# First-node loads, bias, one-hots and row shares rearranged in a two-layer graph network kernel

**Profile.** One profiled execution on the slowest core, in us unless ns is written; L12 is line 12 of the kernel. 1 busy time (PEld: TensorE's weight loads), 2 busy tenths in 40 slices (PEclk: granted clock), 3 DMA queues, 4 the chain that ended last, 5 costly groups with the idle time before them and its releaser, 6 DMA issues.

```text
span 807.6 us, 22915 instructions
## 1 busy us (share of the span) xinstructions
PE 720.7 (89%) x5841; PEld 692.6 (86%) x5841; DVE 667.2 (83%) x1025; ACT 591.5 (73%) x1923; POOL 593.6 (74%) x631
## 2 busy tenths in 40 slices
PE   0489889999999999999979999999889989989896
PEld 0479888889999999999968999899889989989885
DVE  7868888889889889889548888888888888888881
ACT  8788676777877877878467777777777777777661
POOL 7777777677777777777747777777777777777773
PEclk9999999999999999999989999999999999999998
DMA  7422223223233223223222222222222222222221
GB/s 237 128 54 74 72 77 84 62 77 84 72 79 81 73 77 85 73 75 84 76 61 57 57 62 59 59 62 62 60 61 60 58 59 65 60 58 62 59 60 46
DMA packets 50810, 58.82 MB, mean 73 GB/s; under 512 B 14076, under 2 KB 39664, under 8 KB 50672
## 3 DMA queue, kind: packets, MB, share of 16 engines
q0 software_dynamic: 19968, 40.93, 19.8%
q1 hardware_dynamic: 28512, 15.60, 6.6%
q10 hardware_dynamic: 2192, 0.73, 0.4%
HBM read 46.08 MB, written 4.84 MB: 63 GB/s over the span
## 4 chain that ended last, share of the span: by engine, by line
PE 32%; issue 18%; DVE 16%; POOL 15%; SPq 6%; DMA 3%; ACT 3%; DVEq 3%; ACTq 2%; POOLq 0%
POOL gathered L401 15%; PE gather_ps L1021 13%; DVE source_onehot L746 10%; PE window_ps L976 8%; PE edge_ps L1021 5%; SPq L300 4%; DMA gathered<-rows,slot_index 3%; DVEq L717 2%; PE block_ps L1076 2%; DVE sums L728 2%; PE other_block_ps L1036 2%; SPq L303 1%; ACT select L520 1%; ACT select L512 1%; ACTq L300 1%
## 5 line engine op out<-in xcount | busy, mean ns | idle before, releaser
L401 POOL DMA_INDIRECT gathered<-rows,slot_index x608 | 575.2, 946 | 198.7 <-issue 172.3
L746 DVE TENSOR_TENSOR source_onehot<-other_block_ps,constants_sb 128x1664 fp32r<-128x1664 f32 (+1 forms) x276 | 497.5, 1817 | 38.3 <-PE other_block_ps L1036 22.4
L520 ACT ACTIVATE select<-select,weight,minus_weight 128x96 f32<-128x96 f32 x766 | 301.4, 457 | 86.0 <-issue 60.5
L1021 PE MATMUL gather_ps<-parts,source_onehot 128*128 128x256 f32 x2300 | 304.2, 285 | 8.6 <-DVE source_onehot L746 8.6
L1021 PEld LDWEIGHTS gather_ps<-parts,source_onehot 128*128 128x128 f32 x2300 | 278.9, 188 | 9.9 <-DVE source_onehot L746 9.9
L512 ACT ACTIVATE select<-constants_sb,key 128x96 f32<-128x96 f32 x766 | 226.5, 364 | 16.7 <-issue 16.7
L976 PE MATMUL window_ps<-select,gathered 128*128 128x96 f32 x1492 | 199.3, 276 | 20.0 <-DMA gathered<-rows,slot_index 13.7
L976 PEld LDWEIGHTS window_ps<-select,gathered 128*128 128x128 f32 x1492 | 184.6, 193 | 26.6 <-issue 12.1
L1021 PE MATMUL edge_ps<-parts,source_onehot 128*128 128x256 f32 x1150 | 157.2, 288 | 7.0 <-DVE parts L765 2.7
L1021 PEld LDWEIGHTS edge_ps<-parts,source_onehot 128*128 128x128 f32 x1150 | 142.1, 190 | 14.3 <-DVE source_onehot L746 10.3
L728 DVE TENSOR_TENSOR sums<-sums,window_ps 128x96 f32 x392 | 98.2, 251 | 63.0 <-DVE sums L728 31.3
(11 more groups left out here) (94 smaller groups left out, 231.2 us busy)
## 6 DMA issues: line engine op xcount, KB each, us to landing
rowwise_rows<-rows SPq DMA_DIRECT2D x1536, 0.5 KB
act_rows<-rows ACTq DMA_DIRECT2D x1024, 0.5 KB
gathered<-rows,slot_index POOLq DMA_INDIRECT x608, 2.6
sums<-zeros SPq DMA_DIRECT2D x24, 256.0 KB
x_sb<-x_blocks SPq DMA_DIRECT2D x5, 320.0 KB, 5.6
rows<-h_rows SPq DMA_DIRECT2D x5, 320.0 KB, 2.8
rows<-h_rows SPq DMA_DIRECT2D x24, 64.0 KB
out_rows<-h_rows SPq DMA_DIRECT2D x24, 64.0 KB
```

The lines of the kernel that those rows point to most:

```text
L401: nc.gpsimd.indirect_dma_start(out=gathered[:, s, k, :], out_offset=None, in_=rows[l], in_offset=bass.IndirectOffsetOnAxis(ap=slot_index[: ...
L520: last = nc.scalar.activation(select[:, s, k, :], select[:, s, k, :], ACT.Relu, bias=weight[:, ds(g * GROUP + k, 1)], scale=minus_weight[: ...
L746: nc.vector.tensor_tensor(source_onehot[:, blocks, :], sources_ps[:, None, k * P:(k + 1) * P].to_broadcast([P, count, P]), node_id[:, bloc ...
L1021: last = nc.tensor.matmul(gather_ps[q // len(HALVES)][:, 0:PARTS * F], source_onehot[:, b, :], parts[l][:, b, :, :].rearrange("p q f -> p ...
```

**Old kernel.**

| | before |
|---|---|
| time, median of 3 (lowest to highest) | 811.39 us (810.45 to 813.66) |
| profiled execution: its time, its span | 809.4 us, 807.6 us |
| TensorE busy, granted clock | 720.7 us (89%), 0.990 |
| VectorE busy | 667.2 us (83%) |
| ScalarE busy | 591.5 us (73%) |
| GpSimd busy | 593.6 us (74%), 608 gathers of 946 ns (L401) |
| software DMA queue q0 | 40.93 MB, 19.8% |
| hardware DMA queue q1 | 15.60 MB in 28,512 packets, 6.6% |
| clears of the sums by SP (`sums<-zeros`) | 24 of 256 KB |
| single rows by SP, by ScalarE | 1536, 1024 of 0.5 KB |
| TensorE busy from 300 to 404 us | 102.2 of 104 us |

**Computes.**

```python
h  = jnp.maximum(_layernorm(x), 0.0)
ew = (edge_weight - edge_weight.min()) / (edge_weight.max() - edge_weight.min() + 1e-08)
def conv(h, W, root, bias):
    m = sum((edge_type == r)[:, None] * (h[src] @ W[r]) for r in range(4)) * ew[:, None]
    return jax.ops.segment_sum(m, dst, num_segments=3125) + h @ root + bias
out = x + conv(jax.nn.relu(conv(h, W1, root1, b1)), W2, root2, b2)
```

**Modification.**

- VectorE loads the eight first nodes of a lap with one multi-value load, near the end of the lap before, straight from `base_sb`; the packed table `first_nodes` and its division and remainder go away.
- The addition of layer 1's bias to `x` moves from the laps of layer 0 to two wide additions before layer 1's first window. The irregularity test spreads over laps 8 to 18.
- Layer 1's first source columns, spread and two one-hot pieces move ahead of layer 0's last result and of the branch round the general path; TensorE's 24 and 12 idle transposes before layer 1 go away, and 12 are put in each layer ahead of its last window.
- SP issues 36 rows a lap in layer 0 and 38 in layer 1 (32 before); row laps are spread anew, with a seventh in layer 1. SP clears the sums four blocks at a time, and loads the flag before its last wait.
- ScalarE loads its row starts while it waits for a slot. TensorE's general path becomes a loop.

```diff
-ROWWISE_LAPS = (4, 8, 12, 16, 20, 24)
-ROWWISE_PER_LAP = 32
+ROWWISE_LAPS = ((4, 7, 11, 14, 17, 21), (4, 7, 11, 14, 17, 21, 24))
+ROWWISE_PER_LAP = (36, 38)
+CLEARED_BLOCKS = 4
+ACT_ROWS_PER_GROUP = 6
...
-        def if_irregular(eng):
+        def flag_value(eng):
             eng.wait_ge(flag_ready, 1)
-            return eng.If(eng.value_load(irregular_flag[0:1, 0:1], min_val=0, max_val=1) != 0)
+            return eng.value_load(irregular_flag[0:1, 0:1], min_val=0, max_val=1)
+        def if_irregular(eng):
+            return eng.If(flag_value(eng) != 0)
...
+        def clears_so_far(b):
+            return (b + 1) // CLEARED_BLOCKS
...
-                if fin is regular_finish[0]:
-                    sp.dma_start(sums_of[:, :, ds(b * P, P)], zeros[:, :].rearrange("p (r n) -> p r n", r=R)
+                if fin is regular_finish[0] and (b + 1) % CLEARED_BLOCKS == 0:
+                    first = b + 1 - CLEARED_BLOCKS
+                    sp.dma_start(sums_of[:, :, first * P:(b + 1) * P],
+                                 zeros[:, None, 0:CLEARED_BLOCKS * P].to_broadcast([P, R, CLEARED_BLOCKS * P])
                                  ).then_inc(fin["sums_released"], 16)
...
+                flag = flag_value(sp) if fin is regular_finish[l] else None
                 sp.wait_ge(fin["stored"], 16 * BLOCKS)
+                return flag
...
+            def load_starts(l, lap):
+                if lap >= ACT_ROWS_FROM and loaded[l] < P * len(ACT_ROW_LAPS) and len(starts) < ACT_ROWS_PER_GROUP:
+                    starts.extend(row_starts(mybir.EngineType.Activation, act_row_index, loaded[l] // P, loaded[l] % P,
+                                             INDEX_RUN))
+                    loaded[l] += INDEX_RUN
...
-                    if not starts:
-                        starts.extend(row_starts(mybir.EngineType.Activation, act_row_index, i, p, INDEX_RUN))
...
             def replace_index(l, g, s):
+                load_starts(l, g // SLOTS)
                 act.wait_ge(windows_summed[l], g - SLOTS + 1)
...
-            def bias_own_rows(b):
-                nc.vector.tensor_tensor(x_sb[:, b * F:(b + 1) * F], x_sb[:, b * F:(b + 1) * F], b_sb[1][:, :], ALU.add
-                                        ).then_inc(x_biased, 1)
-            def window_cols(g):
-                both = dve.value_load(first_nodes[0:1, ds(g, 1)], min_val=0, max_val=NODE_UNIT * N_NODES - 1)
-                return [both % NODE_UNIT, both // NODE_UNIT]
+            def bias_own_rows(blocks):
+                own = x_sb[:, blocks.start * F:blocks.stop * F].rearrange("p (b f) -> p b f", f=F)
+                nc.vector.tensor_tensor(own, own, b_sb[1][:, None, :].to_broadcast([P, blocks.stop - blocks.start, F]),
+                                        ALU.add).then_inc(x_biased, 1)
+            def window_cols(lap):
+                windows = slice(lap * SLOTS * PER, min((lap + 1) * SLOTS, GROUPS) * PER)
+                _, firsts = nc.values_load_multi_w_load_instructions(
+                    base_sb[0:1, windows], engines=[mybir.EngineType.DVE], min_val=0, max_val=N_NODES - 1, ...)
+                return list(firsts)
...
+            def next_firsts(lap):
+                firsts[:] = firsts[-2:] + window_cols(lap) if lap > 0 else window_cols(lap)
+                firsts_from[0] = lap * SLOTS * PER - (PER if lap > 0 else 0)
...
-                if MATMUL_FROM[l] == 0:
-                    for q in range(PIECES - 1):
+                    for q in range(len(HALVES), PIECES - 1):
+                        if q == len(HALVES):
+                            dve.wait_ge(params_loaded, 96)
+                            bias_own_rows(HALVES[0])
                         build_piece(l, 0, q)
-                if l == 1:
-                    dve.wait_ge(regular_finish[0]["sums_released"], 16 * LAST)
+                    bias_own_rows(HALVES[1])
+                    dve.wait_ge(regular_finish[0]["sums_released"], 16 * clears_so_far(LAST - 1))
...
                     piece(lap + 1, 4)
-                    add_window(l, g + 3, 3, 1, after)
+                    next_firsts(lap + 1)
+                    add_window(l, g + 3, 3, 1)
...
                 result_block(l, fin, LAST - 1, other_block_ps)
+                if l == 0:
+                    for q in range(len(HALVES)):
+                        build_piece(1, 0, q)
                 result_block(l, fin, LAST, turned_ps)
...
-                    pe.wait_ge(regular_finish[0]["staged"], BLOCKS)
+                    pe.wait_ge(regular_finish[0]["staged"], BLOCKS - 1)
...
-                if matmul_lap(l, 0):
-                    if l == 1:
-                        staged(0, regular_finish[0], LAST - 2)
-                        fill_in(FILL)
-                    spread_sources(l, 0)
-                    if l == 1:
-                        fill_in(FILL // 2)
...
                 sum_group(l, GROUPS - 2, 0, LAPS)
+                staged(l, fin, LAST - 2)
+                fill_in(FILL // 2)
                 sum_last_window(l)
...
                 relations(l, fin, LAST, turned_ps)
+                if l == 0:
+                    spread_sources(1, 0)
                 with if_irregular(pe):
...
-                    for b in range(BLOCKS):
-                        turn_rows(l, fin, b)
-                        multiply_block(l, fin, b, (edge_added, (l + 1) * FULL_TILES * BLOCKS))
+                    with pe.Fori(0, BLOCKS) as b:
+                        pe.wait_ge(again_taken, b + l * BLOCKS + 1)
...
                         staged(l, fin, b)
```

More of the change, by code:

```diff
@@ L105, in gnn_kernel @@
         base_sb = sb("base_sb", [P, WINDOWS], i32)
-        first_nodes = sb("first_nodes", [P, GROUPS], i32)
         ew_sb = sb("ew_sb", [P, TILES])
@@ L141, in gnn_kernel @@
         gathered = sb("gathered", [P, SLOTS, GROUP, F])
-        rowwise_index = sb("rowwise_index", [len(ROWWISE_LAPS), P], i32)
+        rowwise_index = sb("rowwise_index", [len(ROWWISE_LAPS[1]), P], i32)
         rowwise_rows = sb("rowwise_rows", [P, 2, F])
@@ L153, in gnn_kernel @@
         edge_select = sb("edge_select", [P, BCOLS])
+        again_rows = sb("again_rows", [P, F])
         window_ps = [ps(f"window_ps{k}") for k in range(2)]
@@ L187, in gnn_kernel @@
         act_rows_fetched = [[sem(f"act_rows_fetched{l}_{i}") for i in range(len(ACT_ROW_LAPS))] for l in range(2)]
-        rowwise_gathered = [[sem(f"rowwise_gathered{l}_{i}") for i in range(len(ROWWISE_LAPS))] for l in range(2)]
+        rowwise_gathered = [[sem(f"rowwise_gathered{l}_{i}") for i in range(len(ROWWISE_LAPS[l]))] for l in range(2)]
         std_set = sem("std_set")
@@ L236, in gnn_kernel @@
         edge_added = sem("edge_added")
+        again_taken = sem("again_taken")
         def finish_sems(tag):
@@ L246, in gnn_kernel @@
         block = ctx.enter_context(nc.Block())
+        def flag_value(eng):
+            eng.wait_ge(flag_ready, 1)
+            return eng.value_load(irregular_flag[0:1, 0:1], min_val=0, max_val=1)
         def if_irregular(eng):
-            eng.wait_ge(flag_ready, 1)
-            return eng.If(eng.value_load(irregular_flag[0:1, 0:1], min_val=0, max_val=1) != 0)
+            return eng.If(flag_value(eng) != 0)
         LAST = BLOCKS - 1
         SPLIT_LATER = LAPS - 3
-        NODE_UNIT = N_NODES
-        assert NODE_UNIT * N_NODES <= 1 << 24 and PER == 2
+        assert PER == 2
         LAST_TILES = FULL_TILES - (GROUPS - 1) * GROUP
@@ L287, in rowwise, with rowwise_so_far @@
         def rowwise(l, lap, s):
-            return s == 0 and lap in ROWWISE_LAPS
+            return s == 0 and lap in ROWWISE_LAPS[l]
         def row_by_act(l, lap, s):
             return s == 0 and lap in ACT_ROW_LAPS
-        def rowwise_so_far(lap):
-            return sum(before <= lap for before in ROWWISE_LAPS + ACT_ROW_LAPS)
+        def rowwise_so_far(l, lap):
+            return sum(before <= lap for before in ROWWISE_LAPS[l] + ACT_ROW_LAPS)
         def fetch_row(eng, l, start, table, buffer, p, done):
@@ L308, in rowwise_buffer @@
         def rowwise_buffer(l, i):
-            return (l * len(ROWWISE_LAPS) + i) % 2
+            return (l * len(ROWWISE_LAPS[0]) + i) % 2
+        def clears_so_far(b):
+            return (b + 1) // CLEARED_BLOCKS
         def raw_tile(t):
@@ L341, in gather_rowwise @@
                 values = []
-                for row in range(first, min(first + count, P * len(ROWWISE_LAPS))):
+                for row in range(first, min(first + count, P * len(ROWWISE_LAPS[l]))):
                     i, p = row // P, row % P
@@ L346, in gather_rowwise @@
                         if i >= 2:
-                            sp.wait_ge(windows_summed[l], ROWWISE_LAPS[i - 2] * SLOTS + 1)
+                            sp.wait_ge(windows_summed[l], ROWWISE_LAPS[l][i - 2] * SLOTS + 1)
                         elif l == 1:
-                            sp.wait_ge(windows_summed[0], ROWWISE_LAPS[i - 2 + len(ROWWISE_LAPS)] * SLOTS + 1)
```

(117 more changed lines are left out.)

**After the run.** Run time went up by 5.4%.

The changed kernel takes 854.95 us (854.55 to 855.87) against 810.92 us for the kernel before on the same chip: ratio 1.0539, 95% interval 1.0511 to 1.0567. The profiled execution took 854.7 us, its span is 852.9 us.

A forecast was written before the change was run, and what follows sets the result against it. The prediction took GpSimd's row gathers to bound the kernel. Its terms, -3.0 - 1.25 + 2.2 - 0.6 - 0.3 = -2.95 us, led from 811.39 to 808.4 us, expected between 804.6 and 812.4.

The forecast's parts named there:

- the seventh row lap: Layer 1: one more row lap takes one gather off GpSimd's list, a gain of 1.25 us.
- spread evenly: Layer 0: evenly spread row laps, with fewer first-node loads and no bias additions, give back 3 of 3.6 us GpSimd waiting.
- the handover: Layer 0 to layer 1: the clear ahead of the last store grows to 1 MB, charged as 2.2 us lost.
- the tail: End of the kernel: last eight products gain 0.6 us from filled idle time, the earlier flag read about 0.3.
- The other side that was named: Fill-ins cost TensorE 1.1 us, larger clear 2.7, layer 0 waits stay: about 814 us; chance of slower 0.07.
- fewer loads of first nodes and no bias additions in its laps: Layer 0: one first-node load a lap for four, bias additions gone, row laps spread evenly: 3.0 us less GpSimd waiting.
- the flag read earlier: End of the kernel: reading the flag ahead of the final wait gains about 0.3 us.
- TensorE's earlier start: Start of layer 1: TensorE starts some 5 us sooner, which buys almost nothing because GpSimd is saturated.

**Why the prediction was wrong.**

**The main cause.** The new row plan (row laps three or four laps apart instead of four, 36 and 38 rows a lap instead of 32) asks SP's queue for rows faster than it can issue them. The forecast was 808.4 us; 854.95 were measured. A row DMA takes 0.32 us of the queue and a load of 16 start addresses 1.23 us, and SP's stores and clears share it: in layer 0 SP took 16.1 us on average for 36 rows, so some 57 us for 128 (estimate: 128 x 16.1 / 36); row laps three apart want them in some 46 us. From lap 4 to lap 21 that is some 287 us of queue for five lots of 128 rows, against some 262 us in 17 laps of 15.4. TensorE waited 56.2 us for single rows, at eight row laps, 27.7 of them in layer 0, and everything behind it waited too. With the old row plan put back and the rest of the change kept, the kernel took 807.25 us against 854.95, so the row plan costs 47.7 us; put alone into the old kernel it took 866.97 us against 810.25.

**The step that failed** is the one that priced the row plan: "the seventh row lap takes one gather from layer 1, 1.25 us", and row laps "spread evenly" counted only to GpSimd's profit. It counted what leaves GpSimd's list and not what arrives on SP's, by the rule that "only what shortens GpSimd's list, its waits, the handover or the tail counts". In place of 1.25 us gained stood 47.7 us lost. The rows to see it were in the old trace: SP's timeline shows rounds of 15.3 us for 32 rows, store to store, in laps of some 15.4 us, so in layer 0 SP was full already. At the changed kernel's pace, 36 rows in 15.6 us, 256 rows from 34.9 us on are out at some 146 us (estimate: 256 x 15.6 / 36 = 111 us). TensorE used them at 146.66, after a wait of 12.14 us.

**The other side that was named** was not this one either. It gave 814 us from idle transposes ahead of layer 0's last window (1.1 us), a larger clear (2.7 us), and waits in layer 0 that stay. With the old row plan put back, GpSimd's waits above its usual 0.3 us were gone, the handover was 2.2 us longer, and the stretch from layer 0's last gather to its last store, which holds the transposes, was 0.34 us longer (6.42 against 6.08).

**Two halves of the loss.** Whole index loads (104 instead of 139, same rows) brought 854.95 down to 826.93 us: layer 1 then waits for no row, layer 0 still for 25.3 us, where SP starts with less lead. Part of that is how the loads were broken: 38 rows a lap made loads of 14 start addresses that took 3.1 us where 16 take 1.23, and SP's loads in layer 1 fell from 91.4 to 69.4 us when whole. Row laps four apart with the broken loads kept (128 loads) gave 807.57 us. So the spacing is what the queue cannot meet, and the broken loads make it fail in layer 1 as well. The seventh row lap was not tried by itself.

**The terms that held**, priced in the changed kernel with the old row plan put back. Layer 0, with fewer loads of first nodes and no bias additions in its laps: 3.0 us gained by forecast, 4.6 measured (last gather at 397.6 instead of 402.2). The handover: 2.2 us lost by forecast from queueing behind a fourfold clear, 2.2 measured (last store's issue to GpSimd's start, 6.31 against 4.10 us). The tail: 0.6 us forecast for the last products, 0.56 measured (1.16 against 1.72; the granted clock there was 1.00, and 0.63 before); the flag read earlier, 0.3 forecast, 0.4 measured (last store's issue to the end of the span, 3.2 us from 802.63 against 3.5 from 804.06). TensorE's earlier start: first window product 6.4 us behind GpSimd's first gather (410.30 to 416.68) instead of 12.2 (412.39 to 424.59), and as forecast it bought nothing, since layer 1's gathers took 386.1 us against 384.6. The forecast's terms without the seventh row lap summed to -1.7 us; the spans differ by 1.8 (805.8 against 807.6), the medians by 3.0. That the spans agree so well is partly luck: layer 0 gave 1.6 us more than forecast and layer 1's gathers took 1.5 us more.

On the handover the Trainium skill, page "DMA: Bandwidth & Descriptors", section "Queues, rings and completion order", says that on each DMA engine a queue's descriptors are consumed in ring order, though a later one may finish its write before an earlier one. The 2.2 us longer way of a store issued behind a clear of four times the size agrees with it.

**The clock followed the waits.** After a long wait the two products with the late rows took 0.74 us, where they take 0.39 with rows in time, and the granted clock of the stretch from 800 us on, which holds the 13.6 us wait, was 0.84; the two levels are 1.2 and 2.4 GHz. With the old row plan put back the mean granted clock was 0.987 instead of 0.954. TensorE's busy time was 721.0 us against 713.1 there, for the same number of products, so by this count the slower level is worth at most some 8 of the 47.7 us.

**What to carry to other kernels.**

Moving work from a bound engine to a queue needs the queue's own budget: time for one issue, times the issues between two deadlines, with the loads, stores and clears that share it, against the laps between the deadlines. This profile does not count issuing DMAs as busy time, so a full queue does not stand out among its engines. Read the queue's timeline instead: rounds that follow each other without a wait are a full queue, however small its share of the chain (6% here, before the change). And a pace that serves deadlines four laps apart (128 rows in some 57 us, wanted every 62) misses deadlines three laps apart (every 46).

**What the runs showed of the hardware.**

A row DMA of 512 bytes took 0.32 us of SP's queue from one to the next, while the 16 DMA engines were busy for 25 to 27% of the time from 100 to 410 us of the changed kernel: so issuing set the pace, not the transfer. The Trainium skill, page "Trainium Kernel Development and Optimization", section "Key Constraints", says that DMAs issued from several engines share the same 16 DMA engines and that issuing from several "only saves the sequencer's issue time". Here rows issued too slowly from one queue cost 47.7 us; no run moved them to another engine's queue.

A register load from SBUF took longer with more values. On VectorE one value took 0.304 us and eight 0.597 (medians). On SP, where loads began at a multiple of four values, 4 took 0.49 us, 8 took 0.79, 12 took 0.97 and 16 took 1.23. Loads begun two values past a multiple of four took longer: 6 values 1.48 us, 10 values 2.34 and 14 values 3.09, against 0.98, 1.20 and 1.45 begun at a multiple of 16.

Behind a clear a load is slower too: 16 values took 1.9 to 2.0 us behind a clear of 256 KB in the kernel before, and 3.35 to 3.53 behind one of 1 MB in the changed kernel with the old row plan. There the first row came 1.3 us after a store alone (87.55 to 88.87) and 3.5 us after a store with a 1 MB clear (115.89 to 119.39). Why the start and the clear matter was not tried.
